# The last stage of a graph network as one program: groups of 512 tokens in blocks of 128, first and second products interleaved, two additions on GpSimd

## What was changed

`ffn1` becomes one program, unrolled, without a barrier inside. Groups are 512 tokens (12 of them, and one of 106), in blocks of 128. The first products of the next group (eight units of six matmuls with up to 512 columns) are put in pairs between the four blocks' second products (24 matmuls with 256 columns each). Each unit has a PSUM bank of its own in a ring of six, each block one in a ring of two. Gamma, beta and the routing weights are loaded during the stage before. The tokens' rows of the first three groups are loaded at the beginning of the stage. ScalarE makes the high parts of the weights, VectorE the rests; the routing share goes into the split of the gelu's result instead of into W2. GpSimd adds the bias to y and beta to x, VectorE the rest; a group's normalization is finished in the next group's second block.

```diff
@@ -201,6 +201,10 @@
             k.stage(edges, 1)
         with k.phase():
             k.ysum = k.sb("ysum", [P, D])
+            k.gamma = k.sb("f1gamma", [P, 1, D])
+            k.beta = k.sb("f1beta", [P, 1, D])
+            k.wr = k.sb("f1wr", [P, KD, E])
+            k.br = k.sb("f1br", [1, E])
             k.stage(nodes1)
             with k.phase():
                 k.stage(ffn1)
@@ -1693,6 +1697,9 @@
 
                 for g in range(3):
                     load(g)
+                for dst, src in [(k.gamma[:, 0, :], k.a["L1_ffn_gamma"].to_broadcast([P, D])), (k.beta[:, 0, :], k.a["L1_ffn_beta"].to_broadcast([P, D])),
+                                 (k.wr[:, :, :], k.a["L1_ffn_Wr"].rearrange("(h p) e -> p h e", p=P)), (k.br[:, :], k.a["L1_ffn_br"])]:
+                    sp.dma_start(dst, src).then_inc(S("small"), 16)
...
@@ -2206,17 +2214,23 @@
+    UNITS = K * KH
+    WIDE = 4
+    TOK = WIDE * P
+    groups = row_groups(N, WIDE)
+    sizes = [[P] * full + [tail] * (tail > 0) for row, full, tail in groups]
+    NGRP = len(groups)
+    first_block = [sum(len(s) for s in sizes[:g]) for g in range(NGRP + 1)]
+    columns = [slice(groups[g][0], groups[g][0] + sum(sizes[g])) for g in range(NGRP)]
+    BANKS, YBANKS, HRING, IO = 6, 2, 2, 3
+    spare = k.acc[:, KD, :]
+    hT = view(spare, 0, HRING, 2, TOK)
+    yg = view(spare, HRING * 2 * TOK, IO, WIDE, D)
+    b2 = view(spare, HRING * 2 * TOK + IO * WIDE * D, K, D)[0:1]
+    b2m = view(spare, HRING * 2 * TOK + IO * WIDE * D + K * D, K, D)[0:1]
...
+    xp = k.sb("f1xp", [P, 2, 2, KD, TOK], F32R)
+    at = -(-(SBUF_END - nc.sbuf_bytes_remaining) // 32) * 32
+    k.sb("f1arena", [P, 4 * UNITS * TOK + 8])
+    hp = nc.alloc_sbuf_tensor_at("f1hp", [P, 2, 2, UNITS, TOK], F32R, offset=at)
+    w1 = nc.alloc_sbuf_tensor_at("f1w1", [P, K, KD, HID], F32, offset=at + 8 * UNITS * TOK)
+    w2 = nc.alloc_sbuf_tensor_at("f1w2", [P, K, KH, D], F32, offset=at + 8 * UNITS * TOK + 4 * K * KD * HID)
+    psH = [ps[:, n, 0:TOK] for n in range(BANKS)]
+    psY = [ps[:, BANKS + n, 0:D] for n in range(YBANKS)]
+    psM, psL, psP, psB = ps[:, 6, 0:KD], ps[0:1, 6, 64:64 + E], ps[:, 6, 128:128 + K], ps[:, 7, 0:D]
+
...
+            def load(g):
+                sp.dma_start(of_group(yg, g), rows_of_group(k.y3, g)).then_inc(S(f"in{g % IO}"), 16)
+                sp.dma_start(of_group(xg, g), rows_of_group(k.x3, g)).then_inc(S(f"in{g % IO}"), 16)
+
+            for g in range(IO):
+                load(g)
...
             for j in range(K):
+                sp.dma_start(w1[:, j, :, :], a["L1_ffn_W1"][bass.ds(which[j], 1), :, :].rearrange("o (h p) n -> p (o h) n", p=P)).then_inc(S(f"w1_{j}"), 16)
+                sp.dma_start(b1[:, j, :], a["L1_ffn_b1"][bass.ds(which[j], 1), :, :].rearrange("o p c -> p (o c)")).then_inc(S("b1"), 16)
+            for j in range(K):
+                sp.dma_start(w2[:, j, :, :], a["L1_ffn_W2"][bass.ds(which[j], 1), :, :].rearrange("o (c p) n -> p (o c) n", p=P)).then_inc(S(f"w2_{j}"), 16)
+                sp.dma_start(b2[:, j, :], a["L1_ffn_b2"][bass.ds(which[j], 1), :]).then_inc(S("b2"), 16)
+            for g in range(NGRP):
+                sp.wait_ge(S("out"), g + 1)
+                sp.dma_start(rows_of_group(a["out"], g), of_group(xg, g)).then_inc(S(f"stored{g % IO}"), 16)
+                if 1 <= g < NGRP - 2:
+                    sp.wait_ge(S(f"stored{(g - 1) % IO}"), 16 * ((g - 1) // IO + 1))
+                    load(g + 2)
+            for u in range(IO):
+                sp.wait_ge(S(f"stored{u}"), 16 * len(range(u, NGRP, IO)))
...
+            def up(g, n):
+                m, j, c, tok = g * UNITS + n, n // KH, n % KH, sum(sizes[g])
+                if n == 0:
+                    pe.wait_ge(S("xp"), g + 1)
+                if g == 0 and c == 0:
+                    pe.wait_ge(S("w1p"), j + 1)
+                if m >= BANKS:
+                    pe.wait_ge(S("gelu"), m - BANKS + 1)
+                pe.sem_inc(S("pause"), 1)
+                for h in range(KD):
+                    for i, (v, w) in enumerate(PASSES):
+                        last = nc.tensor.matmul(psH[m % BANKS][:, 0:tok], w1p[:, v, j, h, c * P:(c + 1) * P], xp[:, g % 2, w, h, 0:tok],
+                                                start=(h == 0 and i == 0), stop=(h == KD - 1 and i == 2))
+                last.then_inc(S("up"), 1)
+
+            def down(g, b):
+                m, n = first_block[g] + b, sizes[g][b]
+                if b == 0:
+                    pe.wait_ge(S("hp"), (g + 1) * UNITS // 2)
+                if m >= YBANKS:
+                    pe.wait_ge(S("evicted"), m - YBANKS + 1)
+                pe.sem_inc(S("pause"), 1)
+                for i in range(UNITS):
+                    for x, (v, w) in enumerate(PASSES):
+                        last = nc.tensor.matmul(psY[m % YBANKS][0:n, :], hp[:, g % 2, v, i, b * P:b * P + n], w2p[:, w, i // KH, i % KH, :],
+                                                start=(i == 0 and x == 0), stop=(i == UNITS - 1 and x == 2))
+                last.then_inc(S("down"), 1)
+
+            for n in range(UNITS):
+                up(0, n)
+                last = nc.tensor.matmul(psB, ones[:, :], b2m[:, j, :], start=(j == 0), stop=(j == K - 1))
+            pe.wait_ge(S("w2p"), K)
+            pe.wait_ge(S("bias"), 1)
+            for g in range(NGRP):
+                for b in range(WIDE):
+                    if g + 1 < NGRP:
+                        up(g + 1, 2 * b)
+                        up(g + 1, 2 * b + 1)
+                    if b < len(sizes[g]):
+                        down(g, b)
+            pool.wait_ge(S("bias"), 1)
+            for g in range(NGRP):
+                pool.wait_ge(S(f"in{g % IO}"), 32 * (g // IO + 1))
+                pool.sem_inc(S("pause"), 1)
+                nc.gpsimd.tensor_tensor(whole(yg, g), whole(yg, g), along(bias, g), ALU.add).then_inc(S("biased"), 1)
+                nc.gpsimd.tensor_tensor(whole(xg, g), whole(xg, g), along(beta, g), ALU.add).then_inc(S("shifted_x"), 1)
+            nc.scalar.mul(mean[:, :], psM, 1.0 / N).then_inc(S("mean"), 1)
+            for j in range(K):
+                act.wait_ge(S(f"w1_{j}"), 16)
+                nc.scalar.copy(w1p[:, 0, j, :, :], w1[:, j, :, :]).then_inc(S("w1_high"), 1)
+            for j in range(K):
+                act.wait_ge(S(f"w2_{j}"), 16)
+                nc.scalar.copy(w2p[:, 0, j, :, :], w2[:, j, :, :]).then_inc(S("w2_high"), 1)
+            act.wait_ge(S("b1"), 16 * K)
+            act.wait_ge(S("pcol"), 1)
+
+            def gelu(g, i):
+                m, j, tok = g * (UNITS // 2) + i, 2 * i // KH, sum(sizes[g])
+                if i == 0 and g == 1:
+                    act.wait_ge(S("w1p"), K)
+                    act.wait_ge(S("w2p"), K)
+                if i == 0 and g >= 2:
+                    act.wait_ge(S("down"), first_block[g - 1])
+                if m >= HRING:
+                    act.wait_ge(S("hp"), m - HRING + 1)
+                for n in (2 * i, 2 * i + 1):
+                    act.wait_ge(S("up"), g * UNITS + n + 1)
+                    act.sem_inc(S("pause"), 1)
+                    nc.scalar.activation(hT[:, m % HRING, n % 2, 0:tok], psH[(g * UNITS + n) % BANKS][:, 0:tok], ACT.Gelu,
+                                         bias=b1[:, j, n % KH:n % KH + 1]).then_inc(S("gelu"), 1)
+                act.wait_ge(S("gelu"), g * UNITS + 2 * i + 2)
+                act.sem_inc(S("pause"), 1)
+                nc.scalar.activation(hp[:, g % 2, 0, 2 * i:2 * i + 2, 0:tok], hT[:, m % HRING, :, 0:tok], ACT.Copy,
+                                     scale=pcol[:, j:j + 1]).then_inc(S("h_high"), 1)
+
+            def root(g):
+                act.wait_ge(S("var"), g + 1)
+                nc.scalar.activation(whole(mv, g)[:, :, 1:2], whole(mv, g)[:, :, 1:2], ACT.Sqrt, bias=k.eps[0:sizes[g][0], :]).then_inc(S("root"), 1)
+
+            for i in range(UNITS // 2):
+                gelu(0, i)
+            for g in range(NGRP):
+                for b in range(WIDE):
+                    if g + 1 < NGRP:
+                        gelu(g + 1, b)
+                    if b == 0 and g:
+                        root(g - 1)
+            root(NGRP - 1)
...
+            def split_x(g):
+                tok = sum(sizes[g])
+                if g >= 2:
+                    dve.wait_ge(S("up"), (g - 1) * UNITS)
+                dve.sem_inc(S("pause"), 1)
+                mine = k.acc[:, 0:KD, columns[g]]
+                nc.vector.tensor_copy(xp[:, g % 2, 0, :, 0:tok], mine).then_inc(S("x_high"), 1)
+                dve.wait_ge(S("x_high"), g + 1)
+                dve.sem_inc(S("pause"), 1)
+                nc.vector.tensor_tensor(xp[:, g % 2, 1, :, 0:tok], mine, xp[:, g % 2, 0, :, 0:tok], ALU.subtract).then_inc(S("xp"), 1)
+
+            def split_h(g, i):
+                m, j, tok = g * (UNITS // 2) + i, 2 * i // KH, sum(sizes[g])
+                dve.wait_ge(S("h_high"), m + 1)
+                dve.sem_inc(S("pause"), 1)
```

(199 more changed lines are left out.)

3 lines of the change are left out of this document (removed).

## The program it belongs to

```python
N, D, HID, K = 6250, 256, 512, 2                     # xf: (N, D)
logits = mean(xf, axis=0) @ Wr + br                  # 8 experts
rw = softmax(softmax(logits) * scale(softmax(logits)))
top_w, top_i = top_k(rw, K);  top_w = softmax(top_w)
h = gelu(xf @ W1[e] + b1[e])                         # for e in top_i, (N, 512)
out = sum_e top_w[e] * (h @ W2[e] + b2[e])
out = layer_norm(out + xf) * gamma + beta
x = x + out
```

## Baseline

| what | value |
|---|---|
| time, median of 3 runs | 3510.95 us (3510.47 to 3515.87) |
| profiled execution, its own time | 3519.7 us |
| profiled execution, span | 3517.9 us |
| first instruction of the last stage | 3187.3 us into the span |
| from there to the end of the span | 330.6 us |
| first product of the second program | 3222.6 us |
| granted TensorE clock of the whole span | 0.901 |

### One profiled run, no edit

One profiled execution on the slowest core, in us unless ns is written; L12 is line 12 of the kernel. 1 busy time (PEld: TensorE's weight loads), 2 busy tenths in 40 slices (PEclk: granted clock), 3 DMA queues, 4 the chain that ended last, 5 costly groups with the idle time before them and its releaser, 6 DMA issues. The chain is left out here.

```text
span 3517.9 us, 82425 instructions
## 1 busy us (share of the span) xinstructions
PE 2985.7 (85%) x22671; PEld 2247.0 (64%) x22671; DVE 2643.6 (75%) x8437; ACT 2305.9 (66%) x8890; POOL 2105.1 (60%) x2224
## 2 busy tenths in 40 slices
PE   6399999999999864899966489999999999864998
PEld 5266666666666553799955266666666666534998
DVE  6389888888888776344455399999999999884777
ACT  3267676677677533344423399999999999863765
POOL 3677777777777246566631677777777777262000
PEclk9699999999999855899988699999999999956999
DMA  7655555555554156322248555555555555252222
GB/s 185 139 143 135 137 142 136 135 143 136 136 142 129 47 190 202 104 79 79 79 141 250 132 150 150 145 147 142 142 147 144 142 142 142 65 159 75 67 69 66
DMA packets 534216, 460.41 MB, mean 131 GB/s; under 512 B 315116, under 2 KB 457058, under 8 KB 533789
## 3 DMA queue, kind: packets, MB, share of 16 engines
q0 software_dynamic: 90400, 250.88, 25.6%
q1 hardware_dynamic: 442429, 204.60, 23.0%
q10 hardware_dynamic: 960, 0.01, 0.0%
HBM read 378.47 MB, written 76.70 MB: 129 GB/s over the span
## 5 line engine op out<-in xcount | busy, mean ns | idle before, releaser
L904 POOL DMA_INDIRECT e1g<-rows,srcE x832 | 811.3, 975 | 264.7 <-issue 244.2
L1185 ACT ACTIVATE e1msg<-e1g,e1wt 128x32 f32<-128x32 f32 x4160 | 913.4, 306 | 83.2 <-PE ps L1198 79.9
L904 POOL DMA_INDIRECT e0g<-rows,srcE x832 | 805.3, 968 | 259.6 <-issue 249.1
L1173 DVE TENSOR_TENSOR acc<-acc,ps 128x384 f32 x1664 | 896.0, 538 | 69.7 <-PE ps L1198 56.4
L1185 ACT ACTIVATE e0msg<-e0g,e0wd 128x64 f32<-128x64 f32 x2704 | 686.6, 334 | 74.7 <-PE ps L1198 60.0
L1197 PE MATMUL ps<-e0onehot,e0msg 128*128 128x128 f32 x3328 | 624.0, 313 | 10.7 <-issue 4.7
L1197 PE MATMUL ps<-e1onehot,e1msg 128*128 128x128 f32 x3328 | 578.5, 297 | 55.6 <-DVE e1msg L1147 52.6
L1197 PEld LDWEIGHTS ps<-e0onehot,e0msg 128*128 128x128 f32 x3328 | 464.3, 202 | 120.1 <-issue 66.3
L1197 PEld LDWEIGHTS ps<-e1onehot,e1msg 128*128 128x128 f32 x3328 | 439.8, 192 | 158.1 <-issue 84.8
L1198 PE MATMUL ps<-e0onehot,e0wt 128*4 128x128 f32 x1664 | 334.3, 284 | 0.0
L1198 PE MATMUL ps<-e1onehot,e1wt 128*8 128x128 f32 x1664 | 326.9, 278 | 0.0
(11 more groups left out here) (349 smaller groups left out, 4775.7 us busy)
## 6 DMA issues: line engine op xcount, KB each, us to landing
e0relrow<-rel_rows SPq DMA_DIRECT2D x52, 512.0 KB
e1relrow<-rel_rows SPq DMA_DIRECT2D x52, 512.0 KB
ex_xs<-xs SPq DMA_DIRECT2D x56, 257.0 KB, 2.8
e0g<-rows,srcE POOLq DMA_INDIRECT x832
e0edw<-edst SPq DMA_DIRECT2D x832, 3.0 KB
e1g<-rows,srcE POOLq DMA_INDIRECT x832
e1edw<-edst SPq DMA_DIRECT2D x832, 6.0 KB
t_ya<-yab SPq DMA_DIRECT2D x24, 512.0 KB, 6.7
```

Of the source, the lines that this page charges most:

```text
L904: nc.gpsimd.indirect_dma_start(g[:, u, j, :], None, k.rows, bass.IndirectOffsetOnAxis(ap=row, axis=0),).then_inc(S(f"gathered{u}"), 16)
L1173: nc.vector.tensor_tensor(window, window, aggr[j % NSLOT], ALU.add).then_inc(S("added"), 1)
L1185: last = nc.scalar.activation(msg[:, j % NSLOT, h * DH:(h + 1) * DH], g[:, u, j, h * DH:(h + 1) * DH], ACT.Copy, scale=weight(u, j)[:, h, :])
```

## A guess before measuring

The prediction took the last stage's steady part as bound by TensorE, at full clock without a gap. Its terms, 16 - 5 + 11 - 3, gave about 19 us gained, 16 kept: 3495 us, range 3484 to 3508.

## Timing with the edit

The edit hardly moved the run time (-0.4%).

The changed kernel takes 3500.28 us (median of 8 runs, 3496.48 to 3505.92); the kernel before took 3515.13 us in its 8 runs beside it. The ratio is 0.996, with a 95% interval of 0.9951 to 0.997: faster by 0.4%, some 15 us. The profiled execution of the changed kernel took 3502.83 us, with a span of 3501.0 us.

The account below looks back on a forecast made before the run.

Parts of the forecast that it names:

- earlier first product: Beginning of the last stage: first product at about 3207 instead of 3222.6 us, 16 us earlier.
- wait for the bias: Early in the stream: TensorE waits for the bias, copied by VectorE after the first group's last split; about 5 us lost.
- shorter stream: Last stage's products: fewer, wider first products save about 8 us, 24 fewer second products 3; 11 us together.
- tail: Stretch after the last product, 10.6 us before: grows by about 3 us, with two groups finished behind it.
- held back: From about 19 us gained only 16 were kept, as the beginning can lose more.
- The loop that I named as the way to a slower kernel: Steady part: near 22 us per group; at 25.5, ten groups lose 35 us, time about 3527 us; chance of slower 0.06.
- GpSimd's part: Per group: GpSimd takes over bias and beta additions, some 6.6 us; VectorE loses 684 ns each per 250 tokens.

## Review

### Why the prediction was right in its total and wrong in its parts

Forecast were 3495 us, 16 us less than before; measured were 3500.28 against 3515.13 us, about 15 less. The direction and the total were right, the total partly by luck. The sum behind it was 16 us from an earlier first product, 5 lost to a wait for the bias, 11 from a shorter stream, 3 lost in the tail: 19 us, of which 3 were held back in case the beginning lost more. In the profiles the four terms are 20.5, 5.7, 4.2 and 5.4, together 13.6 us. Errors of either sign cancelled in part, and the 3 us held back made up for more than half of the rest, although the beginning, for which they were meant, gained more than forecast.

**The earlier first product is the main cause of the gain: 20.5 us, more than the stage gained in all (13.6 us).** With the old beginning in front of the new stream the kernel was slower than before the change (ratio 1.0037, 1.0023 to 1.0051), and its stage was 20.5 us longer than the changed kernel's, with its first product 20.4 us later. The step was right and too small. I had feared that six loads of 0.5 MB ahead of the weights would hold them up; the first half of W1 landed 5.1 us after its issue all the same. By the profiles, the 20.5 us are made of three parts, none of which was tried by itself. The weights' loads are issued 2.5 us sooner into the stage, without the wait of 3.5 us for the small loads; a part of that is lost again, because VectorE splits the first group's tokens until 3186.2 us and goes on with the routing only then, although TensorE had the logits at 3185.5. The first product needs only the first half of W1, there 5.1 us after the issue, instead of all weights, there after 8.8: 3.7 us. From landing to first product it takes 2.5 instead of 16.8 us, 14.3 less, since W1 needs two short conversions on ScalarE and VectorE, the scaling and splitting of W2 comes behind, and the barrier is gone.

**The wait for the bias cost 5.7 us, 5 forecast.** The forecast put all of it down to waiting until VectorE copies the bias. The wait itself is 2.89 us; 1.06 are the bias products, which stood ahead of the stream before, and 1.7 the twelve matmuls behind the wait at a lower clock (4.47 instead of 2.75 us in the chain of waits, granted clock 0.64). With the waits for W2 and the bias moved to the blocks that need them, first to last product took 280.6 instead of 286.1 us, 0.95 of this from quicker first products that the edit doesn't touch.

**The shorter stream is the step that failed: forecast 11 us, found 4.2** (1.5 us longer in all, less the 5.7 of the bias). I had put 8 us on the first products and 3 on the second ones; added up from the timelines, the first products went from 141.9 to 139.6 us, 2.3 less, and the second ones from 142.7 to 140.8, 1.9 less. I had taken the pace of the matmuls as it stood, 117 ns for about 250 columns, and estimated 226 ns for 512. The first products with 512 columns took 229 ns each, some 1.8 us more in all. I had counted the last group of 106 tokens by its columns; its 48 first products take 107 ns each, 5.1 us, where 106/250 of 117 ns each would be 2.4. The first 48 products of the stream, which begin at a lower granted clock (0.63 from 3200 to 3205 us), took 2.5 us more than a later group's, while those of the kernel before took 1.7 us more; the forecast had neither. The second products, with 128 instead of 125 tokens as their stationary columns, took 119.6 ns each; before, they had taken 118.5, and not the 117 that I had put for all matmuls. So a group takes 22.5 us and not 22.1. What sets the 229 and 119.6 ns was not tried. Taking first and second products in turn isn't at fault: with all first products ahead of all second ones a group took 22.42 us.

**The tail grew by 5.4 us, 3 forecast.** Two groups are finished behind the last product, as I had said. What I missed is the load of the last group: it is issued when group 10 is finished and lands 7 us later, and GpSimd's addition follows it. With this load alone issued one iteration earlier the tail took 12.9 instead of 16.1 us. So the load cost 3.2 us, and finishing two groups 2.2, near the 3 forecast.

**The loop that I named as the way to a slower kernel** (finish, store, load, GpSimd, eviction) never held up the steady part: around 3400 us GpSimd is done with the bias at 3401.9, and the eviction that needs it starts at 3405.3, behind a split that VectorE does first. VectorE waits 2.0 us in all ahead of the evictions of full blocks, and none of that for GpSimd. Only at the very end, where the groups get short, does the same loop show, in the tail.

**GpSimd's part brought nothing.** I had put its two additions at 6.6 us per group, and they take 5.1; VectorE has slack in any case. With both additions back on VectorE it was busy 146 of 200 us in the steady part instead of 136, the stage took 317.1 us against 317.0, and the ratio to the kernel before was 0.9962 against 0.996.

### What to carry to other kernels

Where one engine is busy without a gap at full clock, look first at what stands before its first and behind its last instruction: the stretch before the first product was worth 20.5 us here, and relieving an engine with slack 0. Cut both profiles at the same points (first instruction, first product, last product, end) and compare stretches; terms of a few us that a total hides, of opposite signs, then show. The ring here, which loads a group when an older one is finished, was in time in the middle and late at the end: look at the last group's load by itself.

### What the hardware showed

A matmul with few columns didn't get cheaper below a floor: with 128 stationary columns, 106 moving columns took 107 ns. By the step from 256 to 512 columns (119.6 to 229 ns, 0.43 ns per column) they would have taken about 56 ns, an estimate from these two figures. The Trainium skill, "TensorE: Matmul & The Clock Gate", section "LDWEIGHTS (loading the stationary operand)", puts a weight load at about its column count divided by 1.2, in ns; by estimate that is 107 for 128 columns, and the last group's pace agrees. That the load is what sets it there was not tried by itself.

VectorE's split of the gelu's result, which reads two operands from SBUF, took 2.4 to 3.4 us while GpSimd was adding all the time (one every 3.1 us, in the kernel with the old beginning), and 1.28 us with GpSimd idle. The Trainium skill, "SBUF — State Buffer", section "Who interferes with whom", says that a VectorE instruction with two SBUF inputs contends with a GpSimd instruction that reads SBUF; the trace agrees. Here it touched the path only in the run with the old beginning, where TensorE waited 4.28 us for the splits.

TensorE stood idle for 2.9 us between stretches of full work, and the granted clock was 0.64 in the 4.8 us that followed; without that idle time the same twelve matmuls took 3.02 instead of 4.47 us. In the kernel with the old beginning it stood idle for 4.28 us inside the stream, and the granted clock was 0.66 in the 5 us that followed (3238 to 3243 us).
